# Narrow products side by side, state sums in fours, and a last group that ends in smaller steps

## The diff under test

- The fifth narrow product into the mixing features leaves `lora_in` and is made in `decay_in`, in columns 64 to 95 of the array beside `td_w1` in columns 0 to 63. One tanh of 96 partitions serves both. `mix4` leaves `mix` and is made in `decay_out`, on rows 64 to 95 beside the decay's on rows 0 to 63.
- In the first three groups `wkv_sum` sums four lines in one go, in four blocks of 32 columns; the order of the lines changes so that the first four fall in different blocks.
- An exponential of one element, whose result nobody reads, stands ahead of the last group's first `probs_exp`.
- In the last group the norm's scale and bias of `og` are folded ahead of time: `fold` (ACT) multiplies the gate by half the scale and by half the bias, and `wkv_fold` (PE) puts the bias part through `Wo` into the two banks to which `wkv_out` adds. `gated_last`, `residual_last`, `shift_last`, `lerp_key_last`, `finish_last` and the store work on halves or tiles, and `ffn_key_last` and `wkv_out` take one half of the features at a time.
- Two idle products (`warm.5`, `warm.6`) stand between the last `wkv_out` and the last layer norm's turn.
- The lists of steps and banks of all engines are new.

```diff
-WARM_FIRST, WARM = 5, 5
+WARM_FIRST, WARM = 5, 7
+IN_FOURS = GROUPS - 1
-J_AT = [0, 2, 4, 6, 1, 3, 5, 7]
+J_AT = [0, 2, 1, 3, 4, 6, 5, 7]
...
-    wkv_sum.2.3 wkv_sum.3.3 mix.4.3:0 heads_turn.0.3:2 gate_in.0.3:0 ffn_value.0.2:6 y_turn.0.3:7 wkv_out.0.3:7
-    norm_turn.4.3:7 ffn_key_last.0.3:76 ffn_gate.0.3:7 ffn_value.0.3:6""",
+    decay_out.0.3:27 spread.2.3:06 spread.3.3:41 kvr.2.3:7 wkv_sum.0.3:1 ffn_gate.0.2:4 wkv_sum.1.3 gate_in.0.3:7
+    bonus.0.3:6 wkv_sum.2.3 wkv_sum.3.3 heads_turn.0.3:7 wkv_fold.0.3:16 ffn_value.0.2:4 y_turn.0.3:0 wkv_out.0.3 warm.5.0:4
+    warm.6.0:6 norm_turn.4.3:6 ffn_key_last.0.3:64 ffn_gate.0.3:1 ffn_value.0.3:46""",
...
             def lora_in(_, n):
                 for k in range(HALF):
-                    mm(ps[:, 0:width(n)], w("maa_w1", k, 0, P), xl[:, k, cols(n)], k == 0, k == HALF - 1)
-                for k in range(HALF):
-                    last = mm(ps[DD:DD + DM, T:T + width(n)], w("maa_w1", k, P, P + DM), xl[:, k, cols(n)], k == 0, k == HALF - 1)
+                    last = mm(ps[:, 0:width(n)], w("maa_w1", k, 0, P), xl[:, k, cols(n)], k == 0, k == HALF - 1)
...
             def decay_in(_, n):
                 for k in range(HALF):
-                    last = mm(ps[0:DD, 0:width(n)], w("td_w1", k, 0, DD), xm[:, 1, k, cols(n)], k == 0, k == HALF - 1)
+                    mm(ps[0:DD, 0:width(n)], w("td_w1", k, 0, DD), xm[:, 1, k, cols(n)], k == 0, k == HALF - 1, skip_group_check=True)
+                    last = mm(ps[DD:DD + DM, 0:width(n)], w("maa_w1", k, P, P + DM), xl[:, k, cols(n)], k == 0, k == HALF - 1,
+                              skip_group_check=True)
...
             def decay_out(_, n):
-                ps = claim("decay_out", n)
+                ps = [claim("decay_out", n), claim("mix4", n)]
                 for m in range(HALF):
-                    last = mm(by_half(ps, n)[:, m, :], w("td_w2", 0, m * P, (m + 1) * P, slice(0, DD)), td_h[:, cols(n)])
+                    for k, at in enumerate((slice(0, DD), slice(DD, DD + DM))):
+                        last = mm(by_half(ps[k], n)[:, m, :], w("td_w2", 0, m * P, (m + 1) * P, at), narrow[at, cols(n)])
...
             def wkv_sum(q, n):
-                until(s_prod, S2 * n + SET * (q + 1))
+                many = RJ if n < IN_FOURS else SET
+                until(s_prod, S2 * n + many * (q + 1))
...
+            def wkv_fold(_, n):
+                until(s_affine, n + 1)
+                ps = [claim("wkv_out", n, t) for t in range(TT)]
+                for t in range(TT):
+                    for k in range(HALF):
+                        mm(ps[t][:, 0:E], xl[:, k, t * P:(t + 1) * P], w("Wo", k, 0, E), k == 0, False, skip_group_check=True)
...
             def ffn_key_last(_, n):
-                until(s_key_in, n + 1)
-                for m in range(HALF):
-                    ps = claim("ffn_key_last", n, m)
-                    for k in range(HALF):
+                ps = [claim("ffn_key_last", n, m) for m in range(HALF)]
+                for k in range(HALF):
+                    until(s_key_in, n + 1 + k)
+                    for m in range(HALF):
...
+            def init_exp(_, n):
+                act.wait_ge(s_idle, 1)
+                A(first_exp[:, :], result[:, 0, 0:1], ACT.Exp)
...
             def lora_out(_, n):
-                A(lora[:, cols(n)], bank("lora", n)[:, 0:width(n)], ACT.Tanh)
-                A(lora_last[:, cols(n)], bank("lora", n)[DD:DD + DM, T:T + width(n)], ACT.Tanh).then_inc(s_xl_ev, 1)
+                A(lora[:, cols(n)], bank("lora", n)[:, 0:width(n)], ACT.Tanh).then_inc(s_xl_ev, 1)
...
+            def fold(_, n):
+                for h in range(HALF):
+                    last = A(xl[:, h, cols(n)], gate[:, h, cols(n)], ACT.Copy, scale=half_gn[:, HALF + h:HALF + h + 1])
+                last.then_inc(s_affine, 1)
+                for h in range(HALF):
+                    last = A(gate[:, h, cols(n)], gate[:, h, cols(n)], ACT.Copy, scale=half_gn[:, h:h + 1])
+                last.then_inc(s_affine, 1)
...
+            def gated_last(h, n):
+                dve.wait_ge(s_yT_mm, n + 1)
+                dve.wait_ge(s_affine, n + 2)
+                v.tensor_tensor(yT[:, h, cols(n)], by_half(bank("yT_last", n), n)[:, h, :], gate[:, h, cols(n)], ALU.mult).then_inc(s_y, 1)
...
+            def finish_last(t, n):
+                at = result[:, t, :]
+                dve.wait_ge(s_fv_mm, n + 1 + t)
+                v.scalar_tensor_tensor(at, at, 1.0, bank("ffn_value", n, t)[:, 0:E], ALU.add, ALU.mult).then_inc(s_fv_ev, 1)
+                dve.wait_ge(s_fv_ev, n + 1 + t)
+                v.scalar_tensor_tensor(at, at, 0.5, x1[:, t, :], ALU.mult, ALU.add).then_inc(s_result, 1)
```

More of the change, by code:

```diff
@@ L96 @@
[L96 to L110, removed]
@@ new lines @@
+    key.1.0:3 attention_out.0.0:5 value.1.0:4 value.0.1:5 norm_turn.1.0:2 query.1.0:3 probs_turn.0.1:5 probs_turn.1.1:1
+    scores.1.0:2067 scores_rest.1.0 probs_turn.2.1:5 probs_turn.3.1:3 weigh.0.1:21 weigh.1.1 weigh.2.1 weigh.3.1 key.1.1:7
+    probs_turn.4.0:4 attended_turn.0.1:1 weigh.4.0:42 attention_out.0.1:6 probs_turn.5.0:1 probs_turn.6.0:3 probs_turn.7.0:0
+    weigh.5.0 weigh.6.0 weigh.7.0 attended_turn.1.0:4 norm_turn.1.1:2 attention_out.1.0:0 query.1.1:2 value.1.1:0
+    scores.1.1:2743 norm_turn.2.0:1 scores_rest.1.1 mlp_up.0.0:6 mlp_up.1.0:7 mlp_up.2.0:2 mlp_down.0.0:7 mlp_up.3.0:4
@@ new lines @@
+    mlp_down.1.0 mlp_down.2.0 mlp_down.3.0 probs_turn.4.1:3 probs_turn.5.1:4 norm_turn.0.2:0 weigh.4.1:37 weigh.5.1
+    probs_turn.6.1:4 probs_turn.7.1:2 norm_turn.3.0:0 weigh.6.1 weigh.7.1 query.0.2:2 lora_in.0.0:0 attended_turn.1.1:7
+    mix.0.0:3461 attention_out.1.1:7 kvr.0.0:4 decay_in.0.0:6 kvr.1.0:4 decay_out.0.0:61 spread.0.0:47 norm_turn.2.1:4
+    kvr.2.0:7 mlp_up.0.1:4 value.0.2:7 bonus.0.0:1 mlp_up.1.1:4 mlp_up.2.1:6 key.0.2:4 gate_in.0.0:6 mlp_down.0.1:7
+    mlp_up.3.1:4 scores.0.2:2130 scores_rest.0.2 key.1.2:4 wkv_sum.0.0:2 wkv_sum.1.0 mlp_down.1.1 heads_turn.0.0:3
@@ new lines @@
+    mlp_down.2.1 mlp_down.3.1 probs_turn.0.2:2 value.1.2:1 probs_turn.1.2:5 y_turn.0.0:3 weigh.0.2:02 weigh.1.2
+    probs_turn.2.2:6 wkv_out.0.0:7 weigh.2.2 probs_turn.3.2:6 weigh.3.2 norm_turn.3.1:6 attended_turn.0.2:0 norm_turn.4.0:6
+    attention_out.0.2:2 lora_in.0.1:6 mix.0.1:2073 ffn_key.0.0:6 norm_turn.1.2:0 kvr.0.1:7 query.1.2:0 decay_in.0.1:7
+    scores.1.2:1324 scores_rest.1.2 spread.0.1:67 norm_turn.0.3:1 decay_out.0.1:30 kvr.1.1:2 kvr.2.1:3 probs_turn.4.2:2
+    ffn_gate.0.0:1 probs_turn.5.2:2 weigh.4.2:76 key.0.3:3 probs_turn.6.2:4 probs_turn.7.2:5 weigh.5.2 weigh.6.2 weigh.7.2
@@ new lines @@
+    query.0.3:5 attended_turn.1.2:6 bonus.0.1:7 attention_out.1.2:3 scores.0.3:0564 scores_rest.0.3 value.0.3:3
+    ffn_value.0.0:2 norm_turn.2.2:7 gate_in.0.1:5 mlp_up.0.2:7 mlp_up.1.2:3 mlp_up.2.2:6 mlp_down.0.2:3 mlp_up.3.2:7
+    probs_turn.0.3:0 wkv_sum.0.1:6 wkv_sum.1.1 mlp_down.1.2 heads_turn.0.1:7 mlp_down.2.2 mlp_down.3.2 probs_turn.1.3:6
+    probs_turn.2.3:4 weigh.0.3:05 probs_turn.3.3:6 weigh.1.3 weigh.2.3 weigh.3.3 y_turn.0.1:7 key.1.3:1 norm_turn.3.2:5
+    attended_turn.0.3:0 wkv_out.0.1:7 attention_out.0.3:0 lora_in.0.2:7 mix.0.2:0526 value.1.3:7 norm_turn.4.1:0
@@ new lines @@
+    norm_moments.0.2 masking.4.1 masking.5.1 row_maxima.4.1 norm_var.0.2 row_maxima.5.1 masking.6.1 shifting.4.1
+    shifting.5.1 row_maxima.6.1 shifting.6.1 masking.7.1 row_maxima.7.1 shifting.7.1 residual.2.0 norm_stats.3.0
+    norm_moments.3.0 norm_var.3.0 norm.3.0 shift.0.0 weight_sums.1.1 lerp_in.0.0 attended_norm.1.1 mixing.0.0 mixing.1.0
+    residual.1.1 mixing.2.0 norm_stats.2.1 norm_moments.2.1 norm_var.2.1 mixing.3.0 norm_stats.0.3 mixing.4.0 kv.0.0 kv.1.0
+    scan.0.0 kv.2.0 kv.3.0 scan.1.0 kv.4.0 prod.0.0 scan.2.0 norm_moments.0.3 scan.3.0 norm_var.0.3 prod.1.0 kv.5.0 prod.2.0
@@ new lines @@
+    bonus_value.0.0 kv.6.0 kv.7.0 scan.4.0 prod.3.0 prod.4.0 scan.5.0 prod.5.0 scan.6.0 scan.7.0 prod.6.0 masking.0.2
+    prod.7.0 masking.1.2 masking.2.2 row_maxima.0.2 shifting.0.2 heads_out.0.0 row_maxima.1.2 row_maxima.2.2 head_sums.0.0
+    newton.0.0 newton.1.0 newton.2.0 newton.3.0 newton.4.0 newton.5.0 newton.6.0 newton.7.0 shifting.1.2 newton.8.0
+    shifting.2.2 newton.9.0 newton.10.0 head_norm.0.0 masking.3.2 gating.0.0 residual.2.1 gated.0.0 row_maxima.3.2
+    shifting.3.2 norm_stats.3.1 norm_moments.3.1 wkv_residual.0.0 norm_var.3.1 norm_stats.4.0 norm.3.1 norm_moments.4.0
@@ new lines @@
+    prod.2.1 masking.0.3 masking.1.3 bonus_value.0.1 scan.4.1 row_maxima.0.3 masking.2.3 shifting.0.3 row_maxima.1.3 kv.5.1
+    prod.3.1 scan.5.1 kv.6.1 kv.7.1 prod.4.1 scan.6.1 scan.7.1 prod.5.1 prod.6.1 prod.7.1 gating.0.1 masking.3.3
+    shifting.1.3 heads_out.0.1 row_maxima.2.3 row_maxima.3.3 shifting.2.3 head_sums.0.1 newton.0.1 newton.1.1 newton.2.1
+    shifting.3.3 newton.3.1 newton.4.1 newton.5.1 newton.6.1 residual.2.2 norm_stats.3.2 newton.7.1 newton.8.1 newton.9.1
```

(129 more changed lines are left out.)

185 lines of the change are left out of this document (81 added, 104 removed).

## The program it belongs to

```python
xa = _ln(x, ln1_w, ln1_b)
sx = shift(xa) - xa
xxx = tanh((xa + sx * maa_x) @ maa_w1).reshape(b, l, 5, 32)
xxx = einsum('blfd,fde->blfe', xxx, maa_w2)            # five products over 32 features
xk, xw, xv, xr, xg = xa + sx * (maa_stack + xxx)
w = exp(-exp(time_decay + tanh(xw @ td_w1) @ td_w2))   # 256 -> 64 -> 256
r, k, v, g = xr @ Wr.T, xk @ Wk.T, xv @ Wv.T, silu(xg @ Wg.T)
# per head and time step: a = k v^T, out = r (u a + s), s = a + w s
og = normalise_each_head(out) * gn_w + gn_b
x1 = x + og * g @ Wo.T
xc = _ln(x1, ln2_w, ln2_b)
sx2 = shift(xc) - xc
rr = sigmoid((xc + sx2 * mix_r) @ Wfr.T)
kk = square(relu((xc + sx2 * mix_k) @ Wfk.T))
return x1 + rr * (kk @ Wfv.T)
```

## The kernel as it stood

| | |
|---|---|
| time, median of 3 runs (lowest to highest) | 348.92 us (346.64 to 351.35) |
| profiled execution: its time, its span | 348.22 us, 346.1 us |
| PE busy | 306.4 us, 89% of the span |
| DVE busy | 257.8 us, 74% |
| ACT busy | 170.8 us, 49% |
| POOL busy | 112.3 us, 32% |
| mean granted PE clock, share of full speed | 0.956 |

### One profiled run, no edit

One profiled execution on the slowest core, in us unless ns is written; L12 is line 12 of the kernel. 1 busy time (PEld: TensorE's weight loads), 2 busy tenths in 40 slices (PEclk: granted clock), 3 DMA queues, 4 the chain that ended last, 5 costly groups with the idle time before them and its releaser, 6 DMA issues. The chain is left out here.

```text
span 346.1 us, 6260 instructions
## 1 busy us (share of the span) xinstructions
PE 306.4 (89%) x2342; PEld 229.5 (66%) x2342; DVE 257.8 (74%) x527; ACT 170.8 (49%) x349; POOL 112.3 (32%) x117
## 2 busy tenths in 40 slices
PE   6889797999999999899999999999999589588455
PEld 2668686789667877677887797768658455325343
DVE  3186794593569999979999698897986863997442
ACT  2685768688157437456656765644452224201110
POOL 5064762360271060198224203564300104201000
PEclk9999999999999999999999999989999879969858
DMA  7585500000043000007100000070000000000000
GB/s 222 204 306 191 192 4 0 33 0 2 2 132 81 3 0 32 0 3 190 24 2 2 0 3 31 2 208 6 0 2 1 30 0 1 2 0 0 31 0 30
DMA packets 9245, 17.07 MB, mean 49 GB/s; under 512 B 2176, under 2 KB 5504, under 8 KB 8704
## 3 DMA queue, kind: packets, MB, share of 16 engines
q1 hardware_dynamic: 9216, 16.68, 15.5%
HBM read 14.84 MB, written 1.84 MB: 48 GB/s over the span
## 5 line engine op out<-in xcount | busy, mean ns | idle before, releaser
L638 PE MATMUL bank<-hT,W 128*128 128x256 f32 x224 | 52.2, 384 | 3.5 <-ACT hT L956 2.6
L638 PEld LDWEIGHTS bank<-hT,W 128*128 128x128 f32 x224 | 41.5, 190 | 12.9 <-ACT hT L956 7.6
L1363 DVE TENSOR_TENSOR_SCAN wkv<-dec,wkv 128x512 f32<-128x512 f32 x32 | 39.5, 1260 | 0.4 <-ACT dec L1068 0.4
L638 PE MATMUL bank<-xm,W 128*128 128x256 f32 (+1 forms) x144 | 36.0, 393 | 1.4 <-POOL xm L1540 1.4
L1523 POOL TENSOR_TENSOR probs<-probs,mask1b 128x512 f32<-128x512 f32 x16 | 22.7, 1437 | 39.3 <-DVE probs L1232 39.3
L1540 POOL TENSOR_TENSOR xm<-xm,xe 128x512 f32<-128x512 f32 x20 | 23.9, 1222 | 31.2 <-DVE xm L1326 31.2
L638 PEld LDWEIGHTS bank<-xm,W 128*128 128x128 f32 (+1 forms) x144 | 25.8, 188 | 11.0 <-POOL xm L1540 3.9
L638 PE MATMUL bank<-W,hidden 128*128 128x256 f32 x128 | 30.1, 382 | 0.0
L1232 DVE TENSOR_TENSOR probs<-bank,mask 128x512 f32<-128x512 f32 x32 | 20.6, 681 | 11.1 <-PE bank L638 5.9
L638 PEld LDWEIGHTS bank<-W,hidden 128*128 128x128 f32 x128 | 23.8, 190 | 4.8 <-issue 1.8
L1243 DVE TENSOR_TENSOR probs<-probs,row_max 128x512 f32<-128x512 f32 x32 | 26.0, 833 | 0.2
(11 more groups left out here) (131 smaller groups left out, 599.2 us busy)
## 6 DMA issues: line engine op xcount, KB each, us to landing
wkv<-v_rows SPq DMA_DIRECT2D x18, 256.0 KB, 4.3
W<-weights_dram SPq DMA_DIRECT2D x1, 2048.0 KB, 7.6
W<-weights_dram SPq DMA_DIRECT2D x2, 1024.0 KB, 4.9
W<-weights_dram SPq DMA_DIRECT2D x1, 1280.0 KB, 7.3
x_in<-x_in_dram SPq DMA_DIRECT2D x4, 256.0 KB, 2.8
ctx_in<-ctxT_dram SPq DMA_DIRECT2D x4, 256.0 KB, 3.6
out_dram<-result SPq DMA_DIRECT2D x4, 256.0 KB, 2.2
W<-weights_dram SPq DMA_DIRECT2D x1, 768.0 KB, 6.6
```

Of the source, the lines that this page charges most:

```text
L638: return nc.tensor.matmul(o, lhsT, rhs, start=start, stop=stop, **kw)
L1363: v.tensor_tensor_scan(line, lines(dec, n), line, 0.0, ALU.mult, ALU.add).then_inc(s_scanned, 1)
```

## Measured

New time over old: 1.0165, so slower.

| kernel | median | lowest to highest | ratio to the kernel before, 95% interval |
|---|---|---|---|
| before (4 runs beside it) | 347.85 us | 346.64 to 351.35 us | |
| changed (4 runs) | 355.83 us | 352.46 to 359.30 us | 1.0165 (1.0102 to 1.0229) |

The change made the kernel slower, by 1.0 to 2.3%.

The account below looks back on a forecast made before the run. PE was taken to bound the kernel from 20 to 290 us, DVE a close second. 7.6 (PE) + 0.9 (last group's start) + 2.8 (end) + 0.6 (clock), about 12 us, gave 337 us, range 329 to 345 us.

Parts of the forecast that it names:

- the narrow products set side by side: Fifth narrow product's two parts, beside wider neighbours: nearly free, 6.8 us of PE time over three groups, 60% counted.
- strongest way to the other side: Later groups: DVE, not PE, sets the pace and new lists add waits; the end's gain is eaten, about 348 us.
- PE as the bound: From 20 to 290 us: PE bounds, DVE close second; PE loses some 12.7 us, 60% counted, 7.6 us.
- The sums in fours: State's sums in the first three groups: six goes for twelve pairs free 5.9 us of PE, 60% counted.
- The end: After the last scan: folded scale, halves, tiles and smaller store give 2.8 us, plus about 0.6 us for the clock.
- the two idle products: At the end: about 0.6 us more if they lift the clock a little.
- The last group's layer 1: Last group's start: about 0.9 us gained from the shorter first product and the dropped second tanh.

## Review

### Why the prediction was wrong

The prediction said 337 us (329 to 345) and faster; the kernel became slower, 355.83 against 347.85 us.

**The main cause is one term with the wrong sign: the narrow products set side by side.** The change takes the fifth narrow product of the mixing (one part into 32 columns of the array, one part over 32 rows) and makes it beside the decay's product, which has 64 columns and 64 rows. The prediction held that it would be nearly free there, 6.8 us of PE time over three groups, since the mixing products over 32 rows, four side by side, need only 4.6 us for 64 instructions where 16 of the same length need 4.3 us alone. Those four all have the same shape. The change pairs unequal shapes: 64 columns beside 32 in the first part, 64 rows beside 32 in the second. In the trace such products run strictly one behind the other, 0.55 to 0.58 us apart, and in turn, so that the four products of the first part take 2.25 us and those of the second 2.5 to 3.2 us; the rows of these products in all four groups come to 22.1 us, against 18.3 us in the kernel before and 13.1 us with equal pairs. With the fifth product padded to 64 columns and 64 rows, and nothing else changed, they start some 10 ns apart, the parts take 1.02 and 1.13 us, and the kernel takes 340.4 us in place of 355.83. With the unequal pairs alone in the kernel before it takes 353.42 us (346.74 without), with equal pairs alone 345.56 us. The Trainium skill, "TensorEngine Tiling (Array Packing)", section Key Properties, says: "Changing tiling mode (not just tile) drains the TensorE". The trace agrees, if 64 beside 32 counts as such a change: 0.55 us from start to start in these pairs, and 10 ns in pairs of one shape.

**The loss was larger than the products' own time.** Ahead of the last group's layer 1 the changed kernel lost 11.2 us, 4.4 us of them with PE busy and 6.8 us with PE idle. The shapes hardly touch the idle time: with equal pairs and the same lists PE idles 21.3 us there, against 22.3 us in the changed kernel and 15.5 us before. What the shapes cost is busy time, 259.72 us against 249.77 us with equal pairs, and part of it is the clock. Behind the second group's pairs the granted clock fell from 2.4 to 1.2 GHz for 6.9 us, although PE had counted as busy for 6.92 of the 7.10 us before, with narrow products, scores over 32 rows and transposes; sixteen large products then took 6.28 us, and 3.72 us in the kernel with equal pairs, where the clock stayed up. Behind the third group's pairs it fell once more, and eight large products took 3.47 us there, 1.89 us behind the second group's. These are two places of a single execution; in the trace of the kernel with unequal pairs alone the clock did not fall there, so what the clock costs on average stays open.

**The new lists of steps were not the main cause.** The prediction's strongest way to the other side was that DVE would set the pace and the new lists add waits. With equal pairs the kernel takes 340.4 us with the new lists and 339.79 us with the old ones up to the last group's layer 1 (0.973 and 0.970 of the kernel before), a difference that these runs cannot tell from none, though they leave room for a few us. With unequal pairs the new lists do lose some 6 us more (1.0165 against 0.998 of the kernel before). Why the old ones stand the unequal pairs so much better was not taken apart.

**PE as the bound: half right.** The prediction counted 60% of the PE time that is freed, 4.1 us for the pairs. Where pairs of equal shape were put alone into the kernel before, the kernel took 0.994 of its time (0.990 to 0.998), about 2 us less. Up to the last group's layer 1 PE was busy for 3.6 us less, and yet that stage took 1.7 us longer: in one place PE waited 2.4 us longer for ACT, which stood at lines of the state that come by transfer, and behind that wait the granted clock fell (to 0.55 over the next 2.5 us), so that the same 24 instructions took 7.13 us and not 5.45. What freed PE time is worth depends on what the other engines let through, and for the pairs alone that was about half of what was counted.

**The sums in fours: direction right, size right by luck.** The prediction said 5.9 us freed and 60% of it gained, 3.5 us. Alone they gained 3.1 us by the medians (343.64 against 346.74 us; 0.993 of the time, 0.989 to 0.997). But what they freed was 3.6 us in the three groups, by the sums' rows (1.94, 3.82 and 4.01 us before; 1.93, 2.14 and 2.14 us with fours alone), since in the first group, where all eight lines were ready, the pairs had already run four abreast. So too much was said to be freed and too small a share of it to be gained, and the two errors nearly cancel. The total of 15.7 us for 16 pairs hid this. In the changed kernel it fell to 10.0 us; 1.9 us of that lie in the last group, which still sums in pairs and there ran two of them together.

**The end: direction right, size within what the clock leaves open.** The prediction counted 3.4 us, 0.6 of them for the clock. From the end of the last head norm to the end of the span the changed kernel needs 19.56 us where it needed 26.19, 6.6 us less. Some 2.9 us of that is the clock: the key and gate products took 3.78 and 3.00 us before, partly at 1.2 GHz, and 1.97 and 1.89 us after:

```profile
333.49 3.78 PE L638 MATMUL bank<-xk,W 128*128 128x256 f32 x8 [2.75 <-DVE xk L1279]
337.06 3.00 PE L638 MATMUL bank<-W,xr 128*128 128x256 f32 x8
...
341.06 1.97 PE L655 MATMUL bank<-xk,W 128*128 128x256 f32 x8 [1.73 <-DVE xk L1364]
342.86 1.89 PE L655 MATMUL bank<-W,xr 128*128 128x256 f32 x8
```

That clock is not a lasting gain. In the traces of all eight kernels the old end takes 23.2 to 26.4 us and the new one 18.0 to 21.3 us, some 5 us apart on average; at nearly the same granted clock over this stretch (0.82 with the old end and equal pairs alone, 0.84 with the new end and equal pairs) it is 23.25 against 21.14 us, 2.1 us. In two of the four kernels with the two idle products the key product still took 2.83 and 2.97 us, so they do not keep the clock up by themselves. The last group's layer 1 up to there gained 0.5 us where 0.9 was forecast.

With pairs of equal shape, the one condition that the prediction overlooked, the whole change takes 340.4 us, 0.973 of the kernel before (0.964 to 0.982), inside its range. Its parts were off on both sides there too: the pairs alone brought less than was counted, the end rather more.

### What to carry to other kernels

The products of 64 and 32 columns, and of 64 and 32 rows, shared the array here only once they had the same shape; other mixes were not tried. Where small products are to run side by side, pad the smaller one to the other's columns or rows, even with weights that nobody reads, and look at the starts of the instructions: side by side they lie about 10 ns apart, not half a microsecond. A row that shows such sharing for one shape is no evidence for a mix of shapes, and a group's total does not tell whether its members already overlap. Time freed on the busiest engine counts only as far as the other engines' lists, and the transfers they wait for, follow. And a stretch whose clock differs from one execution to the next is no place to read a gain of a few us from one trace.

### What the runs showed of the hardware

In these pairs a matmul over part of the array waits for the one before it if that one has another width or height, even where the two touch different columns or rows: 0.55 us from start to start, against 10 ns in equal pairs. The weight loads do not run ahead either: on the changed kernel's timeline they stand behind a gap of their own (the last column in brackets), while in the equal pairs the next load starts 0.05 us behind the first product (156.75 against 156.70 us):

```profile
296.68 0.19 PEld L655 LDWEIGHTS bank<-xm,W 128*64 128x64 f32 x2 [0.33 <-issue]
297.26 0.14 PEld L655 LDWEIGHTS bank<-xl,W 128*32 128x32 f32 x2 [0.39 <-issue]
...
297.81 0.19 PEld L655 LDWEIGHTS bank<-xm,W 128*64 128x64 f32 x2 [0.41 <-issue]
```

and with equal pairs:

```profile
156.75 0.14 PEld L655 LDWEIGHTS bank<-xm,W 128*64 128x64 f32 x1
```

And the granted clock fell to a mean of 0.51 for 6.9 us behind a stretch in which the profile calls PE busy for 6.92 of 7.10 us, with narrow products, products over 32 rows and four transposes. With equal pairs it stayed at 1.00 over the 6.1 us behind the same work. In the kernel before with equal pairs alone it fell to a mean of 0.55 for 2.5 us behind a wait of 3.18 us.
